# Splitting the first expert's up weights in the last attention step, and routing tokens by fp16 products

### What does this kernel compute?

```python
def _attn(q, k, v):
    s = jnp.einsum('bhqd,bhkd->bhqk', q, k) * SCALE
    return jnp.einsum('bhqk,bhkd->bhqd', jax.nn.softmax(s, axis=-1), v)

# _L0_xattn_ref: 16 heads of 32; q and both k are layer-normed per head
ctx = _attn(qT, k, v) + DCA_WEIGHT * _attn(qT, k_dca, v_dca)
return ctx @ Wo + bo

# _L0_ffn_ref
scores = jax.nn.softmax(jnp.einsum('bsh,eh->bse', x, Wg), axis=-1)
top_expert = jnp.argmax(scores, axis=-1)
h0 = jax.nn.gelu(x @ W0a.T + b0a, approximate=False); out0 = h0 @ W0b.T + b0b
h1 = jax.nn.relu(x @ W1a.T + b1a);                    out1 = h1 @ W1b.T + b1b
mask0 = (top_expert == 0).astype(x.dtype)[..., None]
return out0 * mask0 + out1 * (1.0 - mask0)

# reference
x = x + jnp.tanh(g_xattn[0]) * _L0_xattn_ref(_layernorm(x), ctx_1024, ...)
x = x + jnp.tanh(g_ffn[0]) * _L0_ffn_ref(_layernorm(x), ...)
```

### What does the change do?

The first expert's four up chunks are loaded and split during the last attention step (B - 1), and two more chunks are loaded there; their tile `ups` is allocated beside the attention's. The routing constants are made by GpSimd at the end of the attention. The last batch's rows are written to a tile of their own, and its store is waited for by the gather and by one weight load, and no more by the attention's end. The one-hot matrices of the rank products are fp16, which `ABSENT` = 2048 goes with. The splits of chunks 12 to 15 stand behind the first tile's `low_hidden` and `high_hidden`, and the second tile waits for 12 split chunks where it waited for all 16. Scores, exponentials and value products go through the key blocks in the order 2, 0, 1, and the value products of a block wait for that block's exponential alone. Fifteen matmuls of `keep_awake` are added in the last step (B).

```diff
...
-ABSENT = 4096
+ABSENT = 2048
 CHAIN = ["K0", "Q", "K1", "K2"]
+KEY_ORDER = [2, 0, 1]
...
+SPLIT_EARLY = 4
+LOADED_EARLY = 6
...
+            ups = over_projections.enter_context(nc.sbuf_tensor("up_split", [P, 2, 2, KC * F], F32R))
+        first_hi, first_lo = sem("first_hi"), sem("first_lo")
+        x_end, end_stored = ring[0:T, 0:C], sem("end_stored")
...
+                    if n == B - 1:
+                        sp.dma_start(x1_dram[one(n, T), :], x_end[:, :]).then_inc(end_stored, 16)
+                        return
...
+                    if b == B - 1:
+                        for n in range(RAWS, LOADED_EARLY):
+                            sp.wait_ge(first_lo, n - RAWS + 1)
+                            load_raw(sp, a, n, raw, first_in)
                     body(st)
                 for par in range(2):
-                    sp.wait_ge(x1_out[par], 16 * (B // 2) + 1)
+                    sp.wait_ge(x1_out[par], 16 * len(range(par, B - 1, 2)) + 1)
...
+                def first_low(n):
+                    dve.wait_ge(first_hi, n + 1)
+                    nv.tensor_tensor(ups[:, 0, 1, n * F:(n + 1) * F], raw[n % RAWS][:, :],
+                                     ups[:, 0, 0, n * F:(n + 1) * F], ALU.subtract).then_inc(first_lo, 1)
...
+                        new = x_end if is_step(st, B) else x1[npar]
                         wait_ready(dve, st, "Wo")
                         dve.wait_ge(x1_out[npar], transfers(d, npar, 0) + 1)
                         dve.wait_ge(s["xb_ready"], st.b)
-                        nv.scalar_tensor_tensor(out=x1[npar][:, :], in0=work[st.bank("Wo")][0:T, :],
+                        nv.scalar_tensor_tensor(out=new[:, :], in0=work[st.bank("Wo")][0:T, :],
                                                 scalar=gates[0:T, 0:1], in1=xb[npar][:, :],
                                                 op0=ALU.mult, op1=ALU.add).then_inc(w_free[st.bank("Wo")], 1)
...
                         shifts(st.b, 3)
+                        if is_step(st, B - 1):
+                            first_low(0)
                         context(st.b, 1)
+                        if is_step(st, B - 1):
+                            first_low(1)
+                            first_low(2)
...
                         context(st.b, 2)
+                        if is_step(st, B - 1):
+                            first_low(3)
...
                 def exps(b, g, tiles):
                     at_least(act, s["pv_ready"], b * NG + (g - 1))
-                    for k in tiles:
-                        n = b * (3 * NG) + (3 * g + k)
+                    for turn in tiles:
+                        n = b * (3 * NG) + (3 * g + turn)
                         act.wait_ge(s["score_ready"], n + 1)
-                        ns.activation(p[g % 2][k][:, :], score[(3 * g + k) % 2][:, 0:G * T],
+                        ns.activation(p[g % 2][KEY_ORDER[turn]][:, :], score[(3 * g + turn) % 2][:, 0:G * T],
...
+                def first_high(n):
+                    act.wait_ge(first_in[n % RAWS], 16 * (n // RAWS + 1))
+                    ns.activation(ups[:, 0, 0, n * F:(n + 1) * F], raw[n % RAWS][:, :], ACT.Copy)\
+                        .then_inc(first_hi, 1)
...
                         row_guess(m)
                     if st.c:
                         shift_rows(st, "mt1", 1)
+                    if is_step(st, B - 1):
+                        act.wait_ge(s["score_ready"], st.b * (3 * NG) + 1)
+                        first_high(0)
+                        first_high(1)
                     if st.c:
                         exps(st.b, 1, (0, 1))
...
+                    if is_step(st, B - 1):
+                        first_high(2)
                     if st.c:
                         shift_rows(st, "mt3", 3)
+                    if is_step(st, B - 1):
+                        first_high(3)
...
+                tri, ones, where, steps, back, ids = routing
+                ng.iota(where[:, :], [[1, P]], base=0, channel_multiplier=0,
+                        allow_small_or_imprecise_dtypes=True).then_inc(route_consts, 1)
...
+                ng.memset(ones[:, :], 1.0).then_inc(route_consts, 1)
+                ng.memset(tri[:, :], 1.0).then_inc(route_consts, 1)
+                pool.wait_ge(route_consts, 6)
+                ng.affine_select(out=tri[:, :], in_=tri[:, :], compare_op=ALU.is_gt, fill=0.0, base=0,
+                                 pattern=[[1, T]], channel_multiplier=-1).then_inc(route_consts, 2)
...
                 def scores(st, g, tiles):
-                    for k in tiles:
-                        n = st.b * (3 * NG) + (3 * g + k)
+                    for turn in tiles:
+                        n, k = st.b * (3 * NG) + (3 * g + turn), KEY_ORDER[turn]
                         at_least(pe, s["exp_ready"], n - 1)
                         for h in range(G):
-                            last = nt.matmul(score[(3 * g + k) % 2][:, h * T:(h + 1) * T],
+                            last = nt.matmul(score[(3 * g + turn) % 2][:, h * T:(h + 1) * T],
                                              kT[st.parity][:, G * g + h, one(k, P)],
                                              qT[st.parity][:, G * g + h, :], start=True, stop=True)
                         last.then_inc(s["score_ready"], 1)
                 def weigh(st, g):
-                    pe.wait_ge(s["exp_ready"], st.b * (3 * NG) + 3 * (g + 1))
                     at_least(pe, s["ctx_free"], st.b * NG + g)
                     if g == 0:
                         pe.wait_ge(vd_in[st.parity], transfers(st.b, st.parity, 1))
-                    for h in range(G):
-                        cols = slice(h * T, (h + 1) * T)
-                        for k, v, width in ((2, v_last, VW), (0, v_first, HD + 1), (1, v_mid, HD + 1)):
-                            last = nt.matmul(pv[0:T, h * VW:h * VW + width], p[g % 2][k][0:USED[k], cols],
-                                             v[st.parity][0:USED[k], G * g + h, :], start=k == 2, stop=k == 1)
+                    for turn, (k, v, width) in enumerate(((2, v_last, VW), (0, v_first, HD + 1), (1, v_mid, HD + 1))):
+                        pe.wait_ge(s["exp_ready"], st.b * (3 * NG) + (3 * g + turn + 1))
+                        for h in range(G):
+                            last = nt.matmul(pv[0:T, h * VW:h * VW + width], p[g % 2][k][0:USED[k], one(h, T)],
+                                             v[st.parity][0:USED[k], G * g + h, :], start=turn == 0 and h == 0, stop=turn == 2,
+                                             skip_group_check=True)
...
-                            nt.matmul(work[1][0:T, :], x_hi[:, n % KC, :], w["wq"][0][:, n % KC, :],
+                            nt.matmul(work[1][0:T, :], x_hi[:, n % KC, :], w["wo"][0][:, n % KC, :],
                                       start=True, stop=True)
...
                         pe.wait_ge(s["ctx_ready"], st.b * NG)
                         turn_rows(st, "cT", ctxn[:, :, :].rearrange("t h d -> t (h d)"))
+                        keep_awake(st, (B,))
...
                         mix(st, 1)
+                        keep_awake(st, (B,))
+                        keep_awake(st, (B,))
...
-        spot = both[0:T, :].rearrange("t (b n) -> t b n", b=B)
+        spot = both[0:T, 0:F].bitcast(F16).rearrange("t (b n) -> t b n", b=B)
+        owner = sb("owner", [T, B, TILES], F16)
...
-        ring = raw + [sb(f"w_more{i}", [P, F]) for i in range(4)]
-        RING = len(ring)
-        w_in = first_in + [sem(f"w_in{n}") for n in range(RAWS, RING)]
+        RING = RAWS + 4
+        order = [n % RAWS for n in range(SPLIT_EARLY, LOADED_EARLY)]
+        ring = [raw[i] for i in order] + [sb(f"w_more{i}", [P, F]) for i in range(4)] + [raw[0]]
+        w_in = [first_in[i] for i in order] + [sem(f"w_in{n}") for n in range(RAWS, RING)] + [first_in[0]]
+        already = [16 * (n // RAWS) for n in range(SPLIT_EARLY, LOADED_EARLY)] + [0] * 4 + [32]
...
-                for n in range(RAWS, len(CHUNKS)):
+                for n in range(LOADED_EARLY, len(CHUNKS)):
                     e, kind, k = CHUNKS[n]
-                    if n >= RING:
-                        sp.wait_ge(s["w_lo"], n - RING + 1)
+                    if n == SPLIT_EARLY + RING - 1:
+                        sp.wait_ge(end_stored, 16)
+                    if n >= SPLIT_EARLY + RING:
+                        sp.wait_ge(s["w_lo"], n - RING - SPLIT_EARLY + 1)
...
-                ng.iota(place[:, :], [[1, P]], base=0, channel_multiplier=0,
-                        allow_small_or_imprecise_dtypes=True).then_inc(s["consts"], 1)
...
                 pool.wait_ge(s["blank"], HELD)
+                pool.wait_ge(end_stored, 16)
                 pool.wait_ge(s["indexed"], 1)
...
-                split(0)
-                dve.wait_ge(s["consts"], 8)
+                dve.wait_ge(route_consts, 8)
                 dve.wait_ge(s["counted"], 1)
...
```

(84 more changed lines are left out.)

3 lines of the change are left out of this document (2 added, 1 removed).

### Where does the old version spend its time?

How to read it: one execution, slowest core, us unless ns; L and a number is a source line. 1 busy time by engine, 2 the same in 40 slices (tenths; PEclk the granted TensorE clock), 3 DMA queues, 4 the chain that set the end, 5 groups by cost and what they waited for, 6 DMA issues and landing times. The chain is left out here.

```text
span 846.1 us, 16056 instructions
## 1 busy us (share of the span) xinstructions
PE 755.7 (89%) x4853; PEld 592.5 (70%) x4853; DVE 587.2 (69%) x1245; ACT 410.7 (49%) x834; POOL 494.8 (58%) x698
## 2 busy tenths in 40 slices
PE   1576779999999999999999999989575999999996
PEld 1354657777777777777777778767463887887885
DVE  7885576787787787787787877755279555655652
ACT  4464445756756656656656656633244222222221
POOL 1688686878888888878888888840131122322310
PEclk9879799999999999999999999989787899999999
DMA  6631743344344434433533534420072010101100
GB/s 198 196 99 35 168 102 68 73 108 80 84 98 78 96 90 77 106 86 74 111 86 74 112 86 76 83 59 12 19 279 99 13 36 28 50 27 39 50 26 25
DMA packets 149817, 69.96 MB, mean 83 GB/s; under 512 B 133679, under 2 KB 137775, under 8 KB 149777
## 3 DMA queue, kind: packets, MB, share of 16 engines
q1 hardware_dynamic: 147376, 62.11, 31.6%
q0 software_dynamic: 2400, 7.34, 2.6%
HBM read 29.82 MB, written 8.68 MB: 46 GB/s over the span
## 5 line engine op out<-in xcount | busy, mean ns | idle before, releaser
L608 DVE TENSOR_REDUCE peak<-top 112x24 f32<-112x384 f32 x256 | 130.4, 551 | 83.5 <-PE top L1165 83.1
L1196 PEld LDWEIGHTS pv_acc<-v,p 128*112 128x112 f32 (+1 forms) x1536 | 158.2, 180 | 19.1 <-issue 13.0
L1196 PE MATMUL pv_acc<-v,p 128*112 128x66 f32 (+2 forms) x1536 | 164.5, 265 | 5.3 <-DVE ctx_parts L625 3.1
L859 ACT ACTIVATE p<-score 128x448 f32<-128x448 f32 x192 | 97.0, 540 | 54.8 <-PE score L1182 51.2
L1502 POOL DMA_INDIRECT out<-x_tile,index x15 | 16.0, 1064 | 133.1 <-DVE x_tile L1583 133.1
L1722 PE MATMUL hidden<-up_split,xt_hi 128*128 (+1 forms) x240 | 79.8, 415 | 6.4 <-DVE down_split L1525 4.7
L1017 POOL TENSOR_TENSOR stack_k<-t_ka,stack_k 128x512 f16<-128x512 f32 (+1 forms) x48 | 57.9, 1207 | 35.0 <-ACT stack_k L828 34.9
L1738 PE MATMUL result<-down_split,h_hi 128*128 (+1 forms) x240 | 76.5, 400 | 1.1 <-DVE h_lo L1576 1.1
L1165 PE MATMUL top<-kT,qT 128*112 128x384 f16 x256 | 68.8, 341 | 5.6 <-DMA kT<-stack_k 2.3
L1002 POOL TENSOR_TENSOR t_ka<-t_kb,t_r 128x512 f32<-128x512 f32 x64 | 68.1, 1064 | 5.0
L1006 POOL TENSOR_TENSOR t_ka<-t_ka,row_kn_w 128x512 f32<-128x512 f32 (+1 forms) x48 | 67.0, 1395 | 3.8
(11 more groups left out here) (237 smaller groups left out, 1759.3 us busy)
## 6 DMA issues: line engine op xcount, KB each, us to landing
y_raw<-in_ctxT SPq DMA_DIRECT2D x16, 375.0 KB, 3.8
x_raw<-in_x SPq DMA_DIRECT2D x16, 224.0 KB, 3.2
x_scratch<-x SPq DMA_DIRECT2D x16, 224.0 KB, 3.3
w_raw<-in_W0aT SPq DMA_DIRECT2D x3, 512.0 KB, 6.4
w_more<-in_W0bT SPq DMA_DIRECT2D x3, 512.0 KB, 5.7
vd_scratch<-vd SPq DMA_DIRECT2D x1, 1056.0 KB, 4.1
v<-vd_scratch SPq DMA_DIRECT2D x16, 66.0 KB, 2.2
w_raw<-in_Wq SPq DMA_DIRECT2D x1, 1024.0 KB, 7.3
```

Of the source, the lines that this page charges most:

```text
L608: nv.tensor_reduce(peak[:, g % 2, 0:W // SEG, h], top[h % 2][0:T, 0:W].rearrange("t (s k) -> t s k", k=SEG), AX.X, ALU.max)\
L859: ns.activation(p[g % 2][k][:, :], score[(3 * g + k) % 2][:, 0:G * T], ACT.Exp, scale=SCALE).then_inc(s["exp_ready"], 1)
L1196: last = nt.matmul(pv[0:T, h * VW:h * VW + width], p[g % 2][k][0:USED[k], cols], v[st.parity][0:USED[k], G * g + h, :], start=k == 2, stop ...
```

### How fast was the old version?

| | |
|---|---|
| median of three runs | 851.13 us (849.05 to 851.4) |
| profiled execution, own time | 847.88 us |
| its span in the trace | 846.1 us |
| busy share of the span | PE 89%, PEld 70%, DVE 69%, ACT 49%, POOL 58% |
| mean granted TensorE clock | 0.955 |
| chain that ended last, by engine | PE 22%, DVE 3%, DMA 1%, issue 1%, POOL 1% (the part that is followed back, from 610.54 us to the end) |

### What did the forecast say?

After attention, one chain through routing, gather and VectorE's weight splits bounds until the second tile's products, then TensorE. -2.2 - 4.5 - 7.5 + 2 + 1 = -11.2 us; leaning slightly further, 851.1 becomes 839.0 us, range 832.5 to 844.5.

### Faster or slower?

The kernel now needs 0.52% less time.

The changed kernel takes 845.06 us, the median of 15 runs (839.58 to 847.58), beside 848.45 us for the kernel before in as many (846.79 to 851.4). The ratio is 0.9948, with a 95% interval of 0.9932 to 0.9964: faster by half a per cent. By the ratio that is some 4.4 us, while the two medians are 3.4 us apart; the forecast was 839.0 us, from a sum of -11.2 us. It started from 851.1 us, the median of the first three of these runs of the kernel before, 2.7 us above the median of all 15. The profiled execution took 847.51 us; its span is 845.8 us, only 0.3 us under that of before, so it is one of the longer executions.

A forecast was written before the change was run, and what follows sets the result against it.

The forecast's parts named there:

- last row store off the path: Between attention and expert stage: the last row store now ends beside the routing, about 2.2 us off.
- splits, constants and rank products: Expert stage's start to index: three VectorE splits and the wait for constants go, rank products get shorter; 4.5 us off.
- splits ahead of the second tile: Behind the gather: second expert's down splits (4.55 us) leave the path, two earlier splits shrink VectorE's queue; together 7.5 us off.
- moved down splits: At the third tile: the moved splits delay its statistics, 1 us given back.
- early splits: Last attention step: four first splits added on ScalarE and VectorE, chunk 3's ahead of the exponentials; 2 us added.
- the late load of chunk 3: Last attention step: chunk 3's split waits for a load that can start only near 591; 2 us counted there.
- The new key order: Value products in the full attention steps: their new order taken as neutral, no us in the sum.

### Why was the prediction wrong?

The direction was right; the size was not, -4.4 us measured against -11.2 us forecast, and 845.06 us lies outside the range of 832.5 to 844.5 us. The terms of the sum beside the two profiled executions, in us:

| term | forecast | traces |
|---|---|---|
| last row store off the path: last mask to the expert stage's start | -2.2 | -1.7 (2.4 to 0.7) |
| splits, constants and rank products: from there to the gather's index | -4.5 | -1.3 (11.9 to 10.6) |
| splits ahead of the second tile: index to the second tile's up products | -7.5 | -5.4 (32.2 to 26.8) |
| moved down splits: second to third tile's up products | +1 | +4.2 (15.3 to 19.5) |
| early splits: 14th of 16 row stores to the last mask | +2 | +2.1 (44.8 to 46.8) |

The steps that failed are the second and the fourth: 3.2 us of gain too many, and 3.2 us of loss too few.

**What made the kernel faster.** Two stretches of the traces. From the last attention mask to the gather's index 14.3 us became 11.3 us, since the store and the making of the constants left that path: the routing's first product started 3.7 us after the mask before and 0.7 us after it now. From the first tile's up products to the third's 33.3 us became 31.6 us. The 176 us behind that are the same. These are readings of the traces; no run put the store, the constants or the early splits back alone, nor took out the fifteen added matmuls of `keep_awake`.

**What kept the gain small, the main cause.** Both times VectorE's queue became shorter at one place, and a fixed order of work took the time back: TensorE's own order in the routing, and VectorE's block of moved splits at the third tile.

- Routing. The prediction took 4.5 us off for three splits, the constants and shorter rank products, and 1.3 us came, nearly all of it from the constants: from the first routing product to the index it was 10.7 us before and is 10.6 us now. The forecast followed VectorE's queue and left out TensorE's. There the rank products stand behind 32 products that spread the up biases, 6.1 us long, which waited 3.2 us more for their load. The rank products could have begun by 618.6 and began at 622.48, so their own gain by fp16, 3.64 to 0.56 us, came to nothing, and VectorE idled 3.66 us. With the rank products alone put first, mask to index fell from 11.3 to 7.7 us.
- Splits ahead of the second tile. The prediction took 7.5 us, and 5.4 us came. From the first up products to the second 18.0 us became 12.1 us, and the way from the index to the first became 0.5 us longer. The chain there is now the first tile's own, with one split of 1.14 us still in it.
- Moved splits. The prediction gave 1 us back for them, and it was 4.2 us. The four deferred splits, 4.63 us on VectorE, stood in one block ahead of the third tile's statistics; TensorE waited 2.86 us and then ran the down products at a lower clock, 7.87 us instead of 5.59 us. With that deferral alone undone the ratio to before stayed, 0.9934 (0.9907 to 0.9961) against 0.9933 (0.9904 to 0.9962), so no gain of it is seen. With the splits spread between VectorE's later steps, the first to the third up products took 26.0 us instead of 31.6 us. How much the block costs hangs on the clock. In the kernel with only the early splits moved, whose expert stage is the same code, the clock was full for the down products, and the second to the third up products took 16.7 us: 1.4 us given back, near the 1 us of the forecast. So 2.7 of the 19.5 us hang on whether the clock falls behind the block, a term that the sum did not have. The clock had its part in this stretch before the change too, where the second up products took 8.40 us instead of 5.59 us.

**The last attention step.** The forecast cost of 2 us is what the trace shows, 46.8 us against 44.8 us, but by another road and in part by luck. The named cause, the late load of chunk 3, is there; ScalarE waits 2.50 us for it. Ahead of it the first low split keeps TensorE from its value products for 1.35 us. In that execution the granted clock then fell to 0.50 over 595 to 600 us, and these products took 3.79 us where they take 2.54 us at full clock. Two other traces of the same attention code have the same wait, the clock at 1.00 behind it and 42.2 and 41.3 us for the step, less than the 44.8 us of the kernel before, whose clock was 0.50 over 565 to 570 us and over 600 to 605 us. With the early splits moved off these waits alone, the step took 40.6 us and the kernel 840.19 us, a ratio 0.0040 lower than that of the changed kernel on the same chip, though the intervals overlap. At full clock in both, the stretch with the moved splits in it took 9.5 us instead of 11.2 us, so their place cost some 1.8 us; the rest of the 6.2 us by which the step was shorter is the clock's course. Why the clock fell in some executions and not in others stays open. Of TensorE's clock the Trainium skill, "TensorE: Matmul & The Clock Gate", section "What's actually happening", says that it drops to 1.2 GHz after idleness and that the point of the change varies between runs. The traces agree: 0.50 of 2.4 GHz in some executions of one code after a wait, 1.00 in others.

**The new key order** was taken as neutral in the full steps, and is: the 13 steps between the first and the 14th row store took 418.7 us before and 419.1 us after.

**Was the forecast sum reachable?** By a further changed kernel, yes. With the rank products first, the last four splits spread and the early splits moved, it takes 834.10 us, a ratio of 0.9812 (0.9772 to 0.9853).

### What carries over to other kernels?

When work is taken off one engine's queue, read the queue of every engine that answers it: here a group of products made six times shorter stood behind older products and their load on the same engine, and gained nothing. Work deferred in one block moved a wait, and was worth something only in pieces between the steps that other engines wait for. Price such a wait together with the clock it may cost TensorE behind it, and compare a stretch between traces only where the granted clock is alike: here the same code took 41.3 to 46.9 us for the last attention step.

### What the hardware did that was not expected

GpSimd's short work stretches under VectorE's splits. The timeline of the changed kernel, GpSimd and VectorE:

```profile
624.10 2.36 DVE L1580 TENSOR_TENSOR down_split<-w_raw,down_split 128x1024 fp32r<-128x1024 f32 x2 [0.79 <-ACT up_split L1715]
624.33 2.12 POOL L1537 DMA_INDIRECT x_tile<-x_scratch,index  x1 [9.17 <-issue]
626.75 1.73 POOL L1537 DMA_INDIRECT x_tile<-x_scratch,index  x1 [0.30 <-issue]
628.78 1.00 POOL L1537 DMA_INDIRECT x_tile<-x_scratch,index  x1 [0.30 <-issue]
...
630.91 1.22 DVE L1580 TENSOR_TENSOR down_split<-w_more,down_split 128x1024 fp32r<-128x1024 f32 x1
631.40 1.60 POOL L1537 DMA_INDIRECT x_tile<-x_scratch,index  x1 [0.30 <-issue]
...
640.47 0.69 POOL L1550 TENSOR_TENSOR tile_newton<-tile_guess 128x1 f32<-128x1 f32 x1
641.24 1.05 POOL L1551 TENSOR_TENSOR tile_newton<-tile_newton,tile_ve 128x1 f32<-128x1 f32 x1
```

A gather instruction takes 1.00 us with no split beside it, and 2.12, 1.73 and 1.60 us with one. A product of 128x1 takes 0.2 us elsewhere, and 0.69 and 1.05 us while VectorE splits from 638.76 to 642.25. It may cost time here: the first tile's statistics are ready at 630.99, and GpSimd turns to them at 633.02, when the fifth gather instruction is done. No run isolates it. The Trainium skill, "SBUF — State Buffer", section "Who interferes with whom", has VectorE and GpSimd share a port pair as an exclusive lock, and a VectorE instruction with two inputs in SBUF, as a split is, contend with a GpSimd instruction that reads SBUF. The 1.1 us by which the first gather instruction is longer beside splits of 1.14 us each agree with it.

The second bias load took 3.33 us from issue to landing in the changed kernel and 1.9 us before. The last row store, issued at 611.66, is in flight beside it only in the changed kernel. That the store delays the load is argued from this, and was not tried alone; the first bias load, issued at 612.71 and so nearer to the store, took 1.9 us, against 1.7 us before.
